# Two cross-attention layers, batch after batch: another order of the key, value and projection tiles

**Profiler page.** One profiled execution on the slowest core, in us unless ns is written; L12 is line 12 of the kernel. 1 busy time (PEld: TensorE's weight loads), 2 busy tenths in 40 slices (PEclk: granted clock), 3 DMA queues, 4 the chain that ended last, 5 costly groups with the idle time before them and its releaser, 6 DMA issues.

```text
span 1921.8 us, 51824 instructions
## 1 busy us (share of the span) xinstructions
PE 1739.1 (90%) x20930; PEld 1196.0 (62%) x20930; DVE 1429.1 (74%) x3355; ACT 1129.7 (59%) x2501; POOL 994.3 (52%) x1077
## 2 busy tenths in 40 slices
PE   2589999999999999999999999999999999999998
PEld 1356666666666666666666666666666666666665
DVE  7777777777777777777777778777778777777763
ACT  1366666566666566566566566566566566566554
POOL 5245654455554455564455564455564455564444
PEclk8699999999999999999999999999999999999999
DMA  2111110111110111110111110111110111110111
GB/s 83 59 28 34 35 20 20 35 30 35 35 25 16 35 30 35 35 31 10 35 30 35 35 34 6 35 30 34 35 35 6 35 33 32 35 35 6 35 21 22
DMA packets 66173, 59.26 MB, mean 31 GB/s; under 512 B 6689, under 2 KB 65169, under 8 KB 65937
## 3 DMA queue, kind: packets, MB, share of 16 engines
q1 hardware_dynamic: 65936, 55.96, 13.1%
HBM read 21.32 MB, written 3.67 MB: 13 GB/s over the span
## 4 chain that ended last, share of the span: by engine, by line
PE 59%; DVE 18%; ACT 17%; issue 3%; POOL 2%; DMA 1%; SPq 1%; POOLq 0%; DVEq 0%; ACTq 0%
PE proj L428 13%; ACT KA L685 11%; PE ops L495 7%; ACT k L686 6%; PE mps L449 5%; PE proj L522 5%; DVE mx L941 4%; PE proj L417 4%; DVE qA L916 4%; PE ops L488 4%; PE sps L471 3%; PE sps L464 3%; DVE qh L911 3%; PE sps L472 2%; PE sps L466 2%
## 5 line engine op out<-in xcount | busy, mean ns | idle before, releaser
L1153 POOL TENSOR_TENSOR KA<-k,KA 64x375 f16<-64x375 f32 x640 | 582.5, 910 | 271.0 <-DVE KA L860 178.8
L941 DVE TENSOR_REDUCE mx<-mps 112x1 f32<-112x375 f32 x1024 | 525.9, 544 | 212.4 <-PE mps L449 207.0
L738 ACT ACTIVATE prob<-sps 128x448 f32<-128x448 f32 (+1 forms) x768 | 408.1, 542 | 237.6 <-PE sps L472 192.6
L449 PE MATMUL mps<-KA,qA 128*112 128x375 f16 x1024 | 293.4, 332 | 32.8 <-DVE mx L941 23.1
L699 ACT ACTIVATE V<-proj 128x512 f32<-128x512 f32 (+1 forms) x192 | 114.9, 599 | 297.1 <-PE proj L428 297.1
L685 ACT ACTIVATE KA<-proj 64x375 f16<-64x375 f32 x512 | 242.6, 474 | 54.3 <-PE proj L417 51.3
L495 PE MATMUL ops<-V,prob 128*64 128x65 f32 (+3 forms) x6144 | 220.2, 223 | 0.0
L1153 POOL TENSOR_TENSOR xTl<-xT,xTh 128x224 f16<-128x224 f32 x64 | 45.2, 706 | 324.3 <-DVE xTh L901 321.9
L449 PEld LDWEIGHTS mps<-KA,qA 128*112 128x112 f16 x1024 | 129.4, 130 | 133.0 <-DVE mx L941 63.1
L495 PEld LDWEIGHTS ops<-V,prob 128*64 128x64 f32 (+3 forms) x6144 | 193.6, 130 | 27.2 <-issue 14.6
L471 PE MATMUL sps<-qA,KA 128*128 128x112 f16 (+1 forms) x1536 | 196.3, 217 | 12.6 <-ACT prob L738 11.4
(11 more groups left out here) (119 smaller groups left out, 3581.6 us busy)
## 6 DMA issues: line engine op xcount, KB each, us to landing
KB<-KA SPq DMA_DIRECT2D x64, 375.0 KB, 5.7
ctx<-in_ctxT SPq DMA_DIRECT2D x32, 375.0 KB, 3.8
KB<-KA SPq DMA_DIRECT2D x64, 93.8 KB, 2.4
x<-in_x SPq DMA_DIRECT2D x32, 112.0 KB, 3.1
out<-xout SPq DMA_DIRECT2D x32, 112.0 KB, 5.5
qB<-mT SPq DMA_DIRECT2D x128, 1.8 KB
wraw<-in_wk SPq DMA_DIRECT2D x1, 1024.0 KB, 6.5
wraw<-in_wq SPq DMA_DIRECT2D x1, 1024.0 KB, 8.6
```

The costliest lines, as they stand in the source:

```text
L449: pe.matmul(mps[0:T, h % 2, 0:S], qA[layer][:, h, :], tile, start=True, stop=True).then_inc(max_full[layer], 1)
L738: nc.scalar.activation(prob[0:rows, u % 4, :], sps[0:rows, u % 2, 0:G], ACT.Exp, scale=SCALE1 if layer else SCALE0).then_inc(exp_done[laye ...
L941: nc.vector.tensor_reduce(mx[layer][0:T, at:at + 1], mps[0:T, h % 2, 0:S], AX.X, ALU.max).then_inc(max_done[layer], 1)
L1153: nc.gpsimd.tensor_tensor(out, a, hi, ALU.subtract).then_inc(done, 1)
```

**Starting point.**

- time, median of 3: 1923.44 us (1922.5 to 1924.72)
- profiled execution: 1924.9 us, span 1921.8 us
- granted TensorE clock, mean: 0.987
- TensorE matmul busy: 1739.1 us (90%)
- VectorE busy: 1429.1 us (74%)
- ScalarE busy: 1129.7 us (59%)
- GpSimd busy: 994.3 us (52%)
- chain that ended last: TensorE 59%, VectorE 18%, ScalarE 17%, issue 3%, GpSimd 2%

**Computes.**

```python
# layer 0
xn = layer_norm(x, ln_gamma, ln_beta)
q = xn @ bit_quant(Wq).T + bq
k = context @ bit_quant(Wk).T + bk
v = context @ bit_quant(Wv).T + bv
probs = softmax(einsum('bqhd,bkhd->bhqk', q, k) * SCALE)       # 16 heads of 16
out = einsum('bhqk,bkhd->bqhd', probs, v).reshape(B, T, C)
x = x + (out @ bit_quant(Wo).T + bo)
# layer 1, on the x of layer 0 and the same context
var = mean(square(x), axis=-1, keepdims=True)
normed = x * rsqrt(var + EPS) * norm_w
q, k, v = split_heads(normed @ wq), split_heads(context @ wk), split_heads(context @ wv)
attn = softmax(einsum('bhqd,bhkd->bhqk', q, k))                # 16 heads of 64
return x + (einsum('bhqk,bhkd->bhqd', attn, v) merged) @ wo
```

**Modification.** The order of turns changes on all three engines, and the amount of work stays the same. The value tiles V1.2 to V1.5 follow the first four pairs of the first attention (before: the first, third and fifth pair, and the end). Of the 16 row scores of layer 1, two were taken at the end of the projection stretch and 14 in the first attention, three to a pair; now six are taken at the end of the projection stretch and ten in the first attention, two to a pair. The split of the next context into its high part runs on ScalarE ahead of the second attention's exponentials instead of after the second of them; its two key tiles come before its value tiles. In the projection stretch the first key tile goes ahead of the queries, the first value tile follows the third key tile, and the last key tile follows the output projection. VectorE takes both high parts of layer 0's output ahead of the masks of the next queries.

```diff
--- before.py
+++ after.py
@@ -49,13 +49,12 @@
 
 
 
-LAYER1 = ("V1.2", "V1.3", "mT1", "V1.4", "V1.5", "oT0", "oT1", "O1")
-AHEAD = ("xT0", "q0", "V0.0", "K0.0", "K0.1", "V0.1", "V0.2", "mT0")
+LAYER1 = ("V1.2", "V1.3", "V1.4", "mT1", "V1.5", "oT0", "oT1", "O1")
+AHEAD = ("xT0", "q0", "K0.0", "K0.1", "V0.0", "V0.1", "V0.2", "mT0")
 BODY_TURNS = (
-    ["V1.2", "V1.3", "mT1", "xT0", "V1.4", "V1.5"]
-    + ["q0", "V0.0", "O0", "K0.0", "K0.1", "V0.1", "xT1", "oT0", "V0.2"]
-    + ["q1.0", "oT1", "K1.0", "q1.1"] + [f"K1.{j}" for j in range(1, 8)]
-    + ["mT0", "O1", "V1.0", "V1.1"]
+    ["V1.2", "V1.3", "V1.4", "mT1", "V1.5", "xT0"]
+    + ["q0", "K0.0", "O0", "K0.1", "V0.0", "V0.1", "xT1", "oT0", "V0.2"]
+    + ["K1.0", "q1.0", "oT1", "K1.1", "q1.1", "K1.2", "V1.0", "K1.3", "K1.4", "K1.5", "K1.6", "mT0", "O1", "K1.7", "V1.1"]
 )
 FIRST_TURNS = [t for t in BODY_TURNS if t not in LAYER1]
 NEAR_LAST_TURNS = [t for t in BODY_TURNS if t not in AHEAD]
@@ -233,7 +232,7 @@
 
         N_CONST_DMA = 2 + 1 + 4 + 3 + 1
         N_W0_DMA = 3 + 4
-        EARLY = 2
+        EARLY = 6
 
         block = ctx.enter_context(nc.Block())
 
@@ -557,20 +556,17 @@
                     if n is not None and u < 10:
                         scores(0, u + 2, n)
                     next_row1()
-                    if b is not None and u == 8:
-                        transpose_max(1, b)
                     if m is not None and u == 8:
                         transpose_x(0, m)
                     if n is not None and u < 10:
                         scores(0, u + 3, n)
-                    next_row1()
                     if n is not None:
                         weigh(0, u, n)
                         weigh(0, u + 1, n)
-                    if b is not None and u in (0, 4, 8):
-                        value_tile1(2 + u // 4, b, 1 - parity)
-                if b is not None:
-                    value_tile1(5, b, 1 - parity)
+                    if b is not None and u == 6:
+                        transpose_max(1, b)
+                    if b is not None and u < 8:
+                        value_tile1(2 + u // 2, b, 1 - parity)
 
 
                 if b is not None:
@@ -584,19 +580,19 @@
                 for u in range(0, 12, 2):
                     if b is not None and u < 10:
                         scores(1, u + 2, b)
-                    if m is not None and u == 2:
+                    if m is not None and u == 0:
                         pe.wait_ge(ctx_split, m + 1)
-                        value_tile0(0, m, 1 - parity)
+                        key_tile0(0, m, 1 - parity)
                     if n is not None and u == 4:
                         project_out(0, n)
                     if m is not None and u == 6:
-                        key_tile0(1, m, 1 - parity)
+                        value_tile0(0, m, 1 - parity)
                     if m is not None and u == 8:
                         value_tile0(1, m, 1 - parity)
                     if b is not None and u < 10:
                         scores(1, u + 3, b)
                     if m is not None and u == 4:
-                        key_tile0(0, m, 1 - parity)
+                        key_tile0(1, m, 1 - parity)
                     if n is not None and u == 8:
                         transpose_x(1, n)
                     if b is not None and u == 10:
@@ -618,26 +614,37 @@
                         pe.wait_ge(k_lo[0], m * 4 + 4)
                         pe.wait_ge(qA0_ready, m + 1)
                     rows0(range(0, 2), m)
+                    key_tile1(0, n, parity)
+                    rows0(range(2, 4), m)
                     queries1(0, n)
                     if b is not None:
                         transpose_out(1, b)
-                    rows0(range(2, 4), m)
-                    key_tile1(0, n, parity)
+                    rows0(range(4, 6), m)
+                    key_tile1(1, n, parity)
+                    rows0(range(6, 8), m)
                     queries1(1, n)
-                    for j in range(1, 8):
-                        key_tile1(j, n, parity)
-                        if j < 7:
-                            rows0(range(2 * j + 2, 2 * j + 4), m)
+                    key_tile1(2, n, parity)
+                    rows0(range(8, 10), m)
+                    if b is None:
+                        pe.wait_ge(w1_lo, 3)
+                    value_tile1(0, n, parity)
+                    key_tile1(3, n, parity)
+                    rows0(range(10, 12), m)
+                    key_tile1(4, n, parity)
+                    rows0(range(12, 14), m)
+                    key_tile1(5, n, parity)
+                    rows0(range(14, H), m)
+                    key_tile1(6, n, parity)
                     if m is not None:
                         transpose_max(0, m)
                     if b is not None:
                         project_out(1, b)
-                    if b is None:
-                        pe.wait_ge(w1_lo, 3)
-                    value_tile1(0, n, parity)
                     pe.wait_ge(qA1_ready, n * 2 + 1)
-                    rows1(range(EARLY), n)
+                    rows1(range(0, 2), n)
+                    key_tile1(7, n, parity)
+                    rows1(range(2, 4), n)
                     value_tile1(1, n, parity)
+                    rows1(range(4, EARLY), n)
 
 
             pe.wait_ge(setup_pool, 7)
@@ -646,10 +653,9 @@
             pe.wait_ge(w0_ok, 1)
             queries0(0)
             pe.wait_ge(ctx_split, 1)
-            value_tile0(0, 0, 0)
             for t in range(2):
                 key_tile0(t, 0, 0)
-            for c in range(1, 3):
+            for c in range(3):
                 value_tile0(c, 0, 0)
             pe.wait_ge(k_lo[0], 4)
             pe.wait_ge(qA0_ready, 1)
@@ -769,31 +775,31 @@
                 for u in range(12):
                     if n is not None:
                         exp(0, u, n)
-                    if u in (3, 7) and b is not None:
-                        values1(2 + u // 4, b)
-                    if u == 10 and b is not None:
-                        row_max(1, b)
                     if u == 4 and m is not None:
                         rsqrt(0, m)
-                    if u == 10 and m is not None:
-                        transposed_x(0, m)
-                if b is not None:
-                    values1(4, b)
+                    if u in (3, 5, 7) and b is not None:
+                        values1((u + 1) // 2, b)
+                    if u == 9 and b is not None:
+                        row_max(1, b)
+                if m is not None:
+                    transposed_x(0, m)
+                if b is not None:
+                    values1(5, b)
+                if m is not None:
+                    split_ctx_hi(m, 1 - parity)
 
                 for u in range(12):
                     if b is not None:
                         exp(1, u, b)
-                    if b is not None and u == 1:
-                        values1(5, b)
-                    if m is not None and u == 1:
-                        split_ctx_hi(m, 1 - parity)
                     if n is not None and u in (1, 2):
                         output0(u - 1, n)
                     if m is not None:
-                        if u == 4:
+                        if u == 3:
+                            key_tile0(0, m)
+                        if u == 7:
+                            key_tile0(1, m)
+                        if u == 9:
                             values0(0, m)
-                        if u in (7, 8):
-                            key_tile0(u - 7, m)
                         if u == 10:
                             values0(1, m)
                     if n is not None and u == 8:
@@ -810,16 +816,19 @@
                 if n is None:
                     output1(1, b)
                 else:
-                    for half in range(2):
-                        queries1(half, n)
-                        if b is not None and half == 0:
-                            output1(1, b)
-                        key_tile(1, half, 1.0, 0.0, n)
-                    for j in range(2, 8):
+                    key_tile(1, 0, 1.0, 0.0, n)
+                    queries1(0, n)
+                    if b is not None:
+                        output1(1, b)
+                    key_tile(1, 1, 1.0, 0.0, n)
+                    queries1(1, n)
+                    key_tile(1, 2, 1.0, 0.0, n)
+                    values1(0, n)
+                    for j in range(3, 7):
                         key_tile(1, j, 1.0, 0.0, n)
                     if m is not None:
                         row_max(0, m)
-                    values1(0, n)
+                    key_tile(1, 7, 1.0, 0.0, n)
                     values1(1, n)
 
             nc.scalar.preload_act_table_set("natural_log_exp_and_others")
@@ -828,10 +837,9 @@
             act.wait_ge(const_in, 16 * N_CONST_DMA)
             transposed_x(0, 0)
             act.wait_ge(gam_ok, 1)
-            values0(0, 0)
```

(35 more changed lines are left out.)

**Forecast.** TensorE was taken to bound the kernel, busy 54.7 of 58.4 us a batch. Gains of 0.7, 0.8 and 0.3 us less a 1.3 us cost gave 0.5 us a batch, 16 us over 31 batches: 1907 us, range 1875 to 1940.

**Effect.** New time over old: 1.077, so slower.

The changed kernel takes 2070.23 us (median of 4, 2069.81 to 2074.7) against 1922.97 us before: ratio 1.077, 95% interval 1.0752 to 1.0789. It is slower by 7.7%.

What follows compares the result with a forecast made beforehand.

Steps and rivals of the forecast that it cites:

- The strongest way to the other side: Between the attentions, query wait and whole context split exposed: 2.3 us against gains of 1.8, plus 0.5 a batch; slower 0.28.
- First output projection: In front of it TensorE waited 1.0 us a batch for GpSimd's low part; earlier high parts should win 0.8 us.
- First attention: TensorE's wait for the last row maximum before the transpose, 0.58 us; fewer, earlier row scores should win 0.7 us.
- Second output projection: In the projection stretch, a value tile lets ScalarE catch up with key evictions; 0.3 of the 1.08 us wait won.
- Boundary between the attentions: Two value tiles no longer cover x's transpose and queries, and the context split runs earlier: a cost of 1.3 us.
- Sum: Whole kernel: a net gain of 0.5 us a batch, 16 us over 31 batches, giving 1907 us.
- the third window of the batch: The projection stretch, read as 20.7 us of a 58.4 us batch, with TensorE standing still for 1.7 us.

**Why the prediction was wrong.**

**The main cause.** The change moves the last key tile of layer 1 behind the output projection. SyncE waits for that tile, then issues in order its copies, the output store and the load of the next x. In the batch compared x lands 5.2 us later, and VectorE, whose order is changed too, asks for it 2.0 us earlier; over the run VectorE waits 146.7 us, 4.7 a batch, with row maxima behind it that TensorE needs. TensorE pauses for 2.8 to 4.7 us a batch, 3.4 in the mean, and then runs at 1.2 GHz for a while. With x loaded early into a second buffer, and every compute order left as changed, the kernel takes 1909.65 us instead of 2070.23. The same early load does nothing for the kernel before (1922.39 us, ratio interval 0.9984 to 1.0003).

**The step that failed.** The prediction of 1907 us (range 1875 to 1940) said that what counts is which gaps of TensorE the moved work fills, and took each term from TensorE's own waits. It followed the moved key tile on TensorE and ScalarE, but not into SyncE's queue, where a wait for that tile stands ahead of a load that has nothing to do with it. So it put the effect of the late tile on the arrival of x at nothing, without a reason. In the profile of before this showed as next to nothing, since VectorE waited only 1.9 us in all for x; what had to be read was the distance, x landing at 979.8 (issued at 976.62, 3.2 us to land) and the statistics at 981.30, a slack of 1.5 us. The move used up more than that. With that key tile alone moved late in the kernel before, and nothing else, it takes 2057.12 us.

**The counter-case.** The strongest way to the other side was given as the boundary between the attentions (1939 us). It was the wrong rival: with the orders around that boundary put back and the last key tile and VectorE's order left changed, the kernel takes 2080.26 us, so the boundary carries none of the loss. The true way to the other side was not among those considered.

**The terms of the sum,** as the runs show them:

- First output projection, 0.8 us a batch from taking the high parts ahead of the query masks: right in kind and nearly in size. TensorE's wait for GpSimd there fell from 31.3 us to 3.1 in all, 0.9 us a batch.
- First attention, 0.7 us: right in kind, somewhat high; the wait it was to remove was 0.6 us. The wait of the maxima's transpose fell from 18.7 to 1.8 us in all, 0.55 us a batch.
- Second output projection, 0.3 us from a value tile that lets ScalarE catch up: wrong. The wait for the key evictions is 32.8 us in the changed kernel and was 32.7; the bubble behind K1.6 is the same that stood behind K1.7.
- Boundary between the attentions, a cost of 1.3 us: too high. TensorE waits 17.5 us for the low part of x and 11.5 us for that of the context, 0.94 us a batch.
- Sum, 0.5 us a batch or 16 us: with x loaded early the change is worth 13 us (1909.65 against 1922.93 us in the same runs). That the two are so close is in part luck. Besides the errors above, three things were in no term. Against the kernel before, TensorE's waits in that kernel for the evictions ahead of layer 1's key tiles fell from 13.4 to 2.2 us and those for exponentials from 11.4 to 0.5, together 0.7 us a batch. A wait of 16.3 us that the profile puts down to no releaser stands in front of row scores, 0.5 us a batch. And the same matmuls are busy for 5.0 us more (1744.1 against 1739.1).

One reading was off, without a consequence for the sum: the third window of the batch ran 1.0 us into the next batch. The batch is 57.4 us long, not 58.4 (the output's last addition starts at 973.38 and again at 1030.77), and TensorE's gaps are 3.7 us in it either way. So the projection stretch took 19.7 us before; it takes 20.7 in the changed kernel, with four row scores more in it.

**Where the lost time lies.** Between the changed kernel and the one with x early, TensorE's wait for row maxima differs by 99.8 us and its busy time for the same matmuls by 63.4 us; together 163.2 us, of 161.2 us between the spans. That VectorE's wait for x (146.7 us) equals the difference of the spans to the kernel before (2068.5 - 1921.8 = 146.7 us) is a coincidence: half clock came on top of the pause, and the rest of the change gave some back. With the last key tile moved alone VectorE waited just 92.9 us, and the kernel lost 134 us (2057.12 against 1923.12).

**Two partial repairs.** Either repair on the compute engines is partial. With the statistics of x moved three row maxima later the kernel took 1940.43 us: VectorE still waited 42.7 us for x, and ScalarE, whose reciprocal root is written ahead of an exponential, waited 75.1 us for the statistics; TensorE waited 24.1 us for that exponential. With the last key tile put back it took 1954.67 us: the wait for x fell to 21.4 us, and TensorE waited 41.1 instead of 20.6 us for row maxima, as the tile no longer stood between the second and the third row score. That wait (20.5 us) and 15.3 us more of busy time for the same matmuls make up most of the 45 us between that kernel and the one with x early; the rest was not traced. Only the early load takes the wait away and leaves the order that the change wanted.

The Trainium skill, "DMA: Bandwidth & Descriptors", section "Anatomy of one DMA — SWDGE (gpsimd) path", says that DMA engines do not wait on semaphores and that any such wait happens on the issuing sequencer before dispatch. The section follows a transfer that GpSimd issues; the trace of the changed kernel agrees for SyncE. It issued nothing between the maxima's copies at 1035.05 and the key copies at 1040.58, though the store's data were there at 1038.2, and the store and the load then followed back to back.

**What to carry to other kernels.**

When a tile moves, follow everybody who waits for it, the queue that issues transfers above all: a wait there holds up every transfer written behind it, and the engine that wants one of those may have no relation to the tile. A wait of nearly zero in the profile is not slack; slack is the distance between a landing and its use, and each move must be compared with that distance. A pause of several microseconds on TensorE has to be priced with the half clock behind it, here some 0.6 us for each microsecond of pause (63.4 on 99.8 us).

**What the runs showed of the hardware.**

- In the changed kernel each of 29 pauses of TensorE, 2.8 to 4.7 us long, was followed by a lower clock: 0.50 to 0.70 in the mean of the next 5 us. With the last key tile alone moved, 29 pauses of 2.9 to 4.4 us did the same (0.50 to 0.68). In the kernel with later statistics the pauses in the steady batches reached 1.85 us at most, and the clock stayed at 1.00 behind the nine longest of them.
- The load of x (112 KB) took 2.0 us to land (median) when issued ahead of the key copies, 3.1 us behind them in the kernel before, and 4.2 us behind them in the changed kernel. The transfer engines were busy for most of it in both: 0.96 of the window from 976.6 to 979.8 us before, 0.97 of that from 1043.5 to 1046.7 us after. In the two batches compared it was issued 4.5 us behind the 0.75 MB of key copies before and 3.6 us behind them after, so these may be what delayed it more; no run separates them from the other transfers.
